# Four PSUM banks as two pairs for the maxima, two for the scores, in an attention kernel

## The edit

The scores get two banks in place of three, and the maxima four, used as two pairs. A step of the maxima holds two tiles throughout, one in each bank of a pair, and VectorE reduces both in one instruction that reads from two banks. A turn has 32 steps in place of 48, placed anew over the 48 places. TensorE waits for the reader of two steps, or two chunks, earlier. The second chunk of each slot now comes behind the first maxima of the slot, so that no two chunks follow each other within a slot.

```diff
-STEPS = [(p, g, tiles) for p in range(2)
-         for g, tiles in [(g, (2 * g, 2 * g + 1)) for g in range(8)] + [(i // 2, (i,)) for i in range(16, NTILE)]]
+STEPS = [(p, g, (2 * g, 2 * g + 1)) for p in range(2) for g in range(NTILE // 2)]
...
-        score_ps = ctx.enter_context(nc.psum_tensor("score_ps", [128, 3, 512], F32))
+        score_ps = ctx.enter_context(nc.psum_tensor("score_ps", [128, 2, 512], F32))
         pv_ps = ctx.enter_context(nc.psum_tensor("pv_ps", [128, 512], F32))
-        max_ps = ctx.enter_context(nc.psum_tensor("max_ps", [128, 3, 512], F32))
+        max_ps = ctx.enter_context(nc.psum_tensor("max_ps", [128, 4, 512], F32))
...
-                    wait(pe, exp_done, b * CHUNKS + (chunk - 2))
+                    wait(pe, exp_done, b * CHUNKS + (chunk - 1))
...
-                    bank = score_ps[:, (ring + chunk) % 3]
+                    bank = score_ps[:, chunk % 2]
...
-                    wait(pe, max_done, b * NSTEP + (k - 2))
+                    wait(pe, max_done, b * NSTEP + (k - 1))
...
-                        s = pe.matmul(max_ps[:, k % 3, n * width:n * width + width], half[:, i:8 * T:NTILE],
+                        s = pe.matmul(max_ps[:, 2 * (k % 2) + n, 0:width], half[:, i:8 * T:NTILE],
...
                     next(steps, None)
-                    next(steps, None)
                     if m:
                         maxima(it - 1, rm, 4 * slot)
+                    next(steps, None)
                     if b:
                         products(it - 2, rb, slot)
...
-                    act.activation(probs[kind][:, 512 * n:512 * n + 512], score_ps[:, (ring + chunk) % 3],
+                    act.activation(probs[kind][:, 512 * n:512 * n + 512], score_ps[:, chunk % 2],
...
-                    src = max_ps[:, k % 3, 0:n * width].rearrange("p (n w) -> p n w", n=n)
+                    src = max_ps[:, 2 * (k % 2):2 * (k % 2) + n, 0:width]
```

## The computation

```python
x = L0_attn_x                                   # (16, 512, 128)
h = layernorm(x)
latent = h @ Wc_down                            # 64 wide
q = (latent @ Wq_up).reshape(B, T, 16, 8)
kv = latent @ Wkv_up
k, v = kv[..., :8], kv[..., 8:]
att = einsum('bthd,bsd->bhts', q, k) / sqrt(8)
att = softmax(where(tril, att, -inf))
x = x + einsum('bhts,bsd->bthd', att, v).reshape(B, T, 128) @ Wc_proj
x_int = clip(round(layernorm(x) / scale), -127, 127)
x = x + einsum('bsi,oi->bso', x_int * scale, ternary_weight - 1) + bias
```

## Baseline

| | before |
|---|---|
| time, median of 3 | 759.38 us |
| time of the profiled execution | 757.22 us |
| its span | 755.5 us |
| granted TensorE clock, mean | 0.929 |
| PE busy | 619.9 us (82%) |
| DVE busy | 514.6 us (68%) |
| POOL busy | 504.7 us (67%) |
| ACT busy | 436.4 us (58%) |
| maxima reduced on DVE (L607) | 376.8 us in 768 instructions |
| maxima on PE (L416) | 249.3 us in 1024 matmuls |
| exponentials on ACT (L527) | 348.6 us in 640 instructions |

### One profiled run, no edit

How to read it: one execution, slowest core, us unless ns; L and a number is a source line. 1 busy time by engine, 2 the same in 40 slices (tenths; PEclk the granted TensorE clock), 3 DMA queues, 4 the chain that set the end, 5 groups by cost and what they waited for, 6 DMA issues and landing times.

```text
span 755.5 us, 16140 instructions
## 1 busy us (share of the span) xinstructions
PE 619.9 (82%) x4808; PEld 332.1 (44%) x4808; DVE 514.6 (68%) x1245; ACT 436.4 (58%) x830; POOL 504.7 (67%) x753
## 2 busy tenths in 40 slices
PE   1378989897986979798697979889798979898862
PEld 1134445454543545445254545545454545554421
DVE  2176768687765877776586778678787867787432
ACT  2113676575664757576465757656666647665750
POOL 8331757678594676849557695858777775867672
PEclk9985999898997999999799999989999989999995
DMA  7322122214040131404013040402212120300000
GB/s 161 92 65 58 44 76 52 71 26 110 17 118 19 33 87 25 111 16 118 19 27 93 23 113 16 119 17 70 64 43 77 38 83 16 104 17 16 16 20 23
DMA packets 82377, 43.70 MB, mean 58 GB/s; under 512 B 29136, under 2 KB 82192, under 8 KB 82192
## 3 DMA queue, kind: packets, MB, share of 16 engines
q1 hardware_dynamic: 81216, 42.34, 21.4%
q10 hardware_dynamic: 1072, 0.27, 0.2%
HBM read 8.66 MB, written 4.19 MB: 17 GB/s over the span
## 4 chain that ended last, share of the span: by engine, by line
PE 45%; POOL 17%; issue 12%; DVE 10%; ACT 8%; SPq 5%; DMA 2%; POOLq 1%; DVEq 0%; ACTq 0%
PE pv_ps L391 14%; PE max_ps L416 11%; POOL probs L799 7%; PE score_ps L369 6%; ACT probs L527 5%; PE score_ps L372 2%; SPq L281 2%; DVE z_hi L679 2%; POOL ln L765 2%; PE aux_ps L400 2%; ACT y_raw L532 2%; PE aux_ps L451 2%; PE aux_ps L462 2%; DVE neg_max L607 2%; DVE xq L682 2%
## 5 line engine op out<-in xcount | busy, mean ns | idle before, releaser
L607 DVE TENSOR_REDUCE neg_max<-max_ps 128x1 f32<-128x352 f32 (+15 forms) x768 | 376.8, 525 | 183.1 <-PE max_ps L416 179.8
L527 ACT ACTIVATE probs<-score_ps 128x512 f32<-128x512 f32 x640 | 348.6, 603 | 170.0 <-PE score_ps L369 129.3
L799 POOL TENSOR_SCALAR_AFFINE_SELECT probs<-probs 128x512 f32<-128x512 f32 x256 | 285.0, 1126 | 175.0 <-ACT probs L527 175.0
L416 PE MATMUL max_ps<-k_max,q_rows 104*128 104x32 bf16 (+15 forms) x1024 | 249.3, 310 | 20.3 <-DVE neg_max L607 12.7
L391 PE MATMUL pv_ps<-probs,v_ones 128*32 128x512 f32 (+3 forms) x2048 | 189.2, 467 | 34.2 <-POOL probs L799 22.3
L416 PEld LDWEIGHTS max_ps<-k_max,q_rows 104*128 104x128 bf16 x1024 | 124.2, 149 | 144.6 <-DVE neg_max L607 66.2
L369 PE MATMUL score_ps<-q_rows,k_rows 107*128 107x512 bf16 x256 | 93.1, 407 | 5.0 <-DMA q_rows<-m_parts 5.0
L391 PEld LDWEIGHTS pv_ps<-probs,v_ones 128*32 128x32 f32 x2048 | 49.0, 112 | 107.9 <-issue 65.4
L372 PE MATMUL score_ps<-q_rows,k_rows 107*128 107x384 bf16 x256 | 80.1, 336 | 0.5 <-ACT probs L527 0.5
L373 PE MATMUL score_ps<-q_rows,k_rows 107*128 107x128 bf16 x256 | 56.6, 221 | 0.0
L458 PE MATMUL aux_ps<-ident,xn 128*128 128x128 f32 x64 | 13.5, 347 | 42.1 <-DVE y_t L619 29.0
(11 more groups left out here) (87 smaller groups left out, 582.2 us busy)
## 6 DMA issues: line engine op xcount, KB each, us to landing
q_rows<-q SPq DMA_DIRECT2D x144, 128.0 KB
xa<-in_L_attn_x_dram SPq DMA_DIRECT2D x16, 256.0 KB, 4.8
xr<-in_L_attn_x_dram SPq DMA_DIRECT2D x16, 256.0 KB, 5.1
out_dram<-o_sb SPq DMA_DIRECT2D x16, 256.0 KB, 2.3
k_max<-kf SPq DMA_DIRECT2D x16, 144.0 KB
k_max<-kf SPq DMA_DIRECT2D x16, 108.0 KB
q_rows<-one_hot SPq DMA_DIRECT2D x3, 512.0 KB, 6.7
q_rows<-m_parts SPq DMA_DIRECT2D x96, 8.0 KB, 2.4
```

The source lines that it names most:

```text
L416: s = pe.matmul(max_ps[:, k % 3, n * width:n * width + width], half[:, i:8 * T:NTILE], k_max[ring][0:K_MAX, n64, PAIR * second:PAIR * seco ...
L527: act.activation(probs[kind][:, 512 * n:512 * n + 512], score_ps[:, (ring + chunk) % 3], ACT.Exp, scale=SCALE).then_inc(exp_done, 1)
L607: dve.tensor_reduce(neg_max[:, p, tiles[0]:tiles[0] + n], src, AX_X, ALU.max, negate=True).then_inc(max_done, 1)
L799: pool.affine_select(out=v, in_=v, compare_op=ALU.is_ge, fill=0.0, base=0, pattern=[[0, 4], [1, TQ], [TQ, 8]], channel_multiplier=-1).then ...
```

## On the chip

Run time went up by 3.6%.

| | before | after |
|---|---|---|
| time, median | 759.36 us (4 runs, 751.79 to 760.5) | 784.58 us (4 runs, 778.82 to 789.35) |
| ratio, 95% interval | | 1.036 (1.031 to 1.042) |
| time of the profiled execution | 757.22 us | 789.35 us |
| its span, granted clock | 755.5 us, 0.929 | 787.4 us, 0.918 |
| DVE busy | 514.6 us | 502.3 us |

The changed kernel is slower by 3.6%, though VectorE has less to do. The mean clock is not the reason: another run of the changed kernel, at 0.928, took 785.64 us, against 757.22 us before at 0.929.

What follows compares the result with a forecast made beforehand. The prediction took TensorE as the bound of the steady part. Per turn, 1.0 us regained less 0.4 us for the third score bank left net 0.6 us; over about 16 turns roughly 9 us less, 750 us, range 738 to 765 us.

Steps and rivals of the forecast that it cites:

- TensorE bounds the steady part: In a steady turn of 43.06 us, TensorE is busy for 37.35 us and VectorE for 30.87 us; TensorE's columns stay the same.
- A joined pair saves about 145 ns: VectorE's reductions of the maxima: 16 joins save 2.3 us of VectorE in a turn, 37 us over 16 sequences.
- Of 3.4 us that TensorE waits for VectorE in a turn, 1.0 us comes back: TensorE's waits for y_t (2.9 us) and a reduction (0.5 us): only part of VectorE's saving comes through, 1.0 us a turn.
- The lost score bank costs 0.4 us in a turn: TensorE's score fills: with two banks it would sometimes wait 0.2 to 0.5 us for exponentials, taken as 0.4 us a turn.
- The way to the other side: Score fills waiting on ScalarE and coarse maxima steps (1.2 us) lose 0.8 us a turn: 772 us; chance of slower 0.29.

## Looking back

### Why the prediction was wrong

The prediction was 750 us (738 to 765), faster; measured were 784.58 us, slower by 3.6% (3.1% to 4.2%). The main cause of the measured outcome is the layout of the maxima that the pairs bring: two wide tiles in one place of TensorE's order and none in the next. A kernel with that layout and two score banks, in which each wide tile still has its own reduction, took 789.8 us; the same kernel with the tiles in their old places took 762.8 us.

**TensorE bounds the steady part.** Right as to which engine is the busier: over eleven steady turns it was busy for 414.2 of 476.4 us before and 427.0 of 495.3 us after, and VectorE for 351.1 and 342.4 us. But "the columns that TensorE computes stay the same" did not mean the same busy time: 12.8 of the 18.9 us that these turns lost are busy time of TensorE. Part of that goes with the clock (0.94 and 0.93 granted); the rest was not taken apart.

**A joined pair saves about 145 ns.** Right for the instruction: 1217 ns against 2 x 679 ns, 141 ns saved. The durations of all reductions together fell as forecast, from 768 x 525 ns = 403 us to 512 x 717 ns = 367 us, 36 us for the 37 forecast. But neighbours overlap, by 26 us in total before (403 - 376.8) and by 9 us after, so the time in which VectorE was busy with them fell by 376.8 - 358.2 = 18.6 us, half of the forecast. VectorE as a whole won only 12.3 us, as xq went from a mean of 1.06 to 1.40 us. In at least 13 of 16 sequences it ended 0.54 to 0.56 us behind GpSimd's x1b, before as after; starting it sooner made it longer. The Trainium skill, in "SBUF — State Buffer", section "SBUF: two separate sides", says that a VectorE operation with two SBUF inputs and a GpSimd operation that reads SBUF exclude each other from a shared port pair, and the one that starts first has it for its whole instruction. By that rule an xq that starts while x1b runs ends no sooner for starting earlier, and the trace agrees: its end stayed 0.55 us behind that of x1b.

**Of 3.4 us that TensorE waits for VectorE in a turn, 1.0 us comes back.** This is the step that failed, and with it the new places of the steps, which the sum put at nothing. It took a shorter sum of reductions for an earlier release of what TensorE waits for. What TensorE waits for is one result at a time, and none came earlier: nothing was regained, and a turn lost 1.7 us. For y_t the timeline of the kernel before shows why: ahead of it on VectorE stand two clippings of 1.2 and 1.3 us, one reduction of 0.5 us and xq, and xq ends with GpSimd's x1b, so a reduction less there gave nothing. TensorE's direct waits at the maxima rose from 12.7 to 28.4 us and those for y_t from 29.0 to 34.8 us. Where two narrow tiles follow the widest ones, TensorE stood for 0.94 us behind a reduction of 1.21 us, where it had stood for 0.54 us behind one of 0.67 us. The clipping ahead of y_t began 0.35 us behind the products where it had begun 0.20 us ahead of them (means). Three slots of twelve, all with wide tiles, lost 1.87 us of a turn. These stops are signs of the loss and not its sum: with the second chunk of scores moved back to its old place, the changed kernel waited only 13.8 us at the maxima, and 16.5 us in place of 8.2 us for exponentials, and took 788.6 us all the same. The Trainium skill, in "Perfetto Trace Analysis", section "Optimizing Scalar/DVE Operations", says that where Vector is not saturated but causes bubbles elsewhere, breaking up instructions may let work be completed sooner. The change did the reverse, with VectorE busy 68% of the span. The runs agree only in part: with the fills in their old places joined wide tiles took 819.3 us and single ones 762.8 us, but in the bunched layout the single ones were no faster (789.8 against 784.6 us).

**The lost score bank costs 0.4 us in a turn.** About right in size: two score banks alone gave 763.6 us, 0.5% (0 to 0.9%) above before, or some 0.3 us in each of 16 turns. That the size came out is luck, since the wait that was to make it up is hardly there: TensorE's direct waits for exponentials at its score fills were 1.8 us in all turns together, against 0.7 us before. The moved chunk alone changed nothing that can be told from zero (757.5 us, ratio 0.991 to 1.000).

**The way to the other side** named coarse steps of two wide tiles and fills that wait for ScalarE, 0.8 us lost in a turn and 772 us. It had the sign, at half the size: a turn lost 1.7 us. Its mechanism is only seen in part. A stop of 0.94 us behind a reduction of two wide tiles is there, but wide tiles reduced singly in the same layout took as long, so the coarse reduction is not what costs. What the prediction never looked at is where the 32 steps land. The order of TensorE is written by hand from costs, each place stands between scores and products of another sequence, and with wide pairs every second place or so runs empty (18 of 48, against 6): VectorE waits for fills for 200.7 us (179.8 us before), and two chunks of scores meet that the change had meant to part.

**How far the cause is settled.** That the layout costs 3.6% is shown by kernels that differ in nothing else. By which stops it does so is not. Spreading the bunched tiles over the empty places gave 777.0 us, 12.8 us of the layout's 27.0 us. The other 14.2 us are in what else the layout moves, most steps by up to a place; this was not taken apart further. It is not one collision: moving the pair ahead of y_t by a place took TensorE's waits for y_t back to 29.3 us and gave 780.4 us, 4 us less, within the spread of the runs. In the bunched layout the joined reduction with its fourth bank neither helps nor hurts measurably (784.6 against 789.8 us, ratios 1.031 to 1.042 and 1.033 to 1.052). With the fills back in their old places it hurts much: 819.3 us, with 55.8 us of waits for reductions, as a pair of banks is then held while its second tile is still to come. So the old layout, which was the good one, was not to be had with pairs in the one form that was tried.

### What to carry to other kernels

Time saved on an engine that is not the bound counts only where the bounding engine waits for it; follow the single result that is waited for, and ask whether it comes earlier, not whether the sum of busy time falls. Above all, a change of the grain rewrites the interleaving of a hand-laid schedule, so read what stands between what after it; that cost 27 us here, against 4 or 5 us for the lost buffer, while the joined instruction itself saved 141 ns each time. Where the parts of a joined instruction are produced at different times, its buffers are held until the last part is there; with the fills in their old places TensorE waited 55.8 us for them. And a wait that has grown in the profile is not yet the cause: try a kernel in which it is gone.

### What the runs showed of the hardware

- One reduction over two banks of PSUM is as fast as over two segments of one: 682 against 691 ns for two times 256 columns.
- Reductions that follow each other on VectorE overlap in part: 768 with a mean of 525 ns, 403 us in sum, kept it busy for 376.8 us. So 256 joins saved 36 us of durations and 18.6 us of busy time.
- VectorE's xq, with two inputs in SBUF, took 1.07 us when it began 0.9 us behind GpSimd's x1b and 1.48 us when it began 0.5 us behind it, and ended 0.55 us behind x1b's end both times.
